# A two-layer graph network on one core: node steps placed otherwise, set-up and last banks rearranged, queues reordered

### What does this kernel compute?

```python
# layer 1: messages, node update, two layer norms
msg_in = concat([x[dst], x[src], edge_attr], axis=1)
messages = relu(msg_in @ W_m1 + b_m1) @ W_m2 + b_m2
aggregated = segment_sum(messages, dst, N)
updated = relu(concat([x, aggregated], 1) @ W_u1 + b_u1) @ W_u2 + b_u2
x1 = layernorm(x + (layernorm(x + updated) * gamma + beta))
# layer 2: two convolutions over the mean of the neighbours, one layer norm
agg(h) = segment_sum(h[src], dst, N) * inv_deg
h1 = relu(x1 @ W_self1 + agg(x1) @ W_neigh1 + b1)
out = layernorm(x1 + h1 @ W_self2 + agg(h1) @ W_neigh2 + b2)
```

### What does the change do?

It changes which turns have no node step, the place of the first node step and of the check that the edges are sorted in the set-up, adds twelve products of the identity with itself in two groups on TensorE (`turn`), gives the last second parts of the node steps four PSUM banks instead of two with their sums left in PSUM, and reorders the lists of the queues of all engines in the three phases.

```diff
-    WITHOUT = (9, 15, 24, 30, 33)
+    WITHOUT = (6, 9, 11, 15, 32)
+    WARM = 6, 6
...
         def bank_g(s):
-            return psG if s < G_WIDE else [psM[2], psG][(s - G_WIDE) % 2]
+            return psG if s < G_WIDE else [psM[2], psG, psM[0], psM[1]][(s - G_WIDE) % 4]
...
+        def rows_g(s):
+            return g_r[:, s % 2] if s < G_WIDE else bank_g(s)[:, :]
...
+            def turn(n):
+                for _ in range(n):
+                    mm(psM[0][:, 0:P], ident[:, :], ident[:, :], start=True, stop=True)
+
+            turn(WARM[0])
             pe.wait_ge(early_step, E_ROWS)
             tr(psE[1][:, 0:2 * EARLY], early_f[:, :], ident[0:2 * EARLY, 0:2 * EARLY]).then_inc(early_step, 1)
+            turn(WARM[1])
             pe.wait_ge(dense_step, D_ROWS)
             tr(psF[0][:, 0:6], vec_rows[:, :, :].rearrange("r h f -> r (h f)"), ident[0:6, 0:6]).then_inc(dense_step, 1)
-            pe.wait_ge(falls_step, L_LANES)
-            tr(psE[0][:, 0:P], falls_lane[:, :], ident[:, :]).then_inc(falls_step, 1)
...
             def f_u(s):
-                if s == 0:
-                    pe.wait_ge(dense_step, D_READY)
...
             def f_r(s):
+                if s == 0:
+                    pe.wait_ge(falls_step, L_LANES)
+                    tr(psE[0][:, 0:P], falls_lane[:, :], ident[:, :]).then_inc(falls_step, 1)
+                    pe.wait_ge(dense_step, D_READY)
                 pe.wait_ge(f_U_sb, count(s))
...
                 if s == G_WIDE:
                     pe.wait_ge(t_out_sb, NCH)
                 else:
-                    wait(pe, g_r_sb, count(s - (1 if s < G_WIDE else 2)))
+                    wait(pe, *(((g_r_sb, count(s - 1)) if s < G_WIDE else (g_r_sb, count(G_WIDE - 1)) if s < G_WIDE + 4 else
+                                (g_out_sb, count(s - 4)))))
...
             begin(0)
             index_columns()
+            edge_weights()
             for m in range(1, M1):
                 begin(m)
-            edge_weights()
+            message_weights()
```

ScalarE no longer waits for all of the node set-up before its first `f_xT_`, but ahead of `f_relu(0)`. VectorE makes the node set-up first and then the check of the order:

```diff
-            rd = lambda n: raw[:, n].rearrange("q a p -> q (a p)")
-            rf = lambda n: rowf[:, n].rearrange("q a p -> q (a p)")
-            dve.wait_ge(raw_in, 16 * 4)
-
-            after(V.tensor_tensor(falls[:, :], rd(2), rd(1), ALU.is_gt))
...
             dve.wait_ge(dense_step, D_COLS)
             V.tensor_tensor(rest_c[:, :], beta_c, bu2_c, ALU.subtract)
+            dve.wait_ge(dense_step, D_SHIFT)
+            V.tensor_tensor(bu1x_c[:, :], bu1_c, psF[1][:, 0:1], ALU.subtract).then_inc(dense_step, 1)
+
+            rd = lambda n: raw[:, n].rearrange("q a p -> q (a p)")
+            rf = lambda n: rowf[:, n].rearrange("q a p -> q (a p)")
+            dve.wait_ge(raw_in, 16 * 4)
+
+            after(V.tensor_tensor(falls[:, :], rd(2), rd(1), ALU.is_gt))
...
-                plus(g_r[:, s % 2], bank_g(s)[:, :], f_x1[:, s % 3], g_o_ps, g_r_sb, s)
+                plus(rows_g(s), bank_g(s)[:, :], f_x1[:, s % 3], g_o_ps, g_r_sb, s)
```

The reordered queues, for one phase the lists of TensorE and of SyncE's DMA queue; those of ScalarE and VectorE, and of phases 2 and 3, are permuted in the same manner:

```diff
             def stage1(m):
                 c = K1 * (m - M1)
-                dense(f_in, node_step(m))
+                edge(look1, c - 2)
                 edge(m_in, c)
                 edge(m_hid_, c - 1)
                 edge(n_yT, c - 2)
                 edge(look2, c - 2)
+                dense(f_in, node_step(m))
+                dense(g_in, node_step(m - 2))
                 edge(m_hid_, c)
                 edge(n_sc, c - 2)
                 dense(f_yT, node_step(m - 1))
                 edge(look1, c - 1)
-                dense(g_in, node_step(m - 2))
                 edge(m_u, c)
...
                 edge(m_in, c + 2)
-                edge(n_r, c - 1)
-                edge(look1, c + 1)
...
             def stage1(m):
                 c = K1 * (m - M1)
-                edge(load_same, c)
-                edge(store_cnt, c - 2)
-                edge(load_ea, c + 1)
+                edge(load_ea, c + 2)
+                edge(load_src, c + 1)
                 edge(store_x1, c - 3)
-                edge(store_cnt, c - 1)
-                edge(store_x1, c - 5)
-                edge(load_same, c - 1)
+                edge(load_same, c + 3)
+                edge(load_ea, c + 4)
+                edge(load_src, c + 3)
+                edge(store_x1, c - 1)
+                edge(load_same, c + 2)
+                dense(store_o, node_step(m - 3))
+                edge(store_cnt, c + 1)
                 dense(load_x, node_step(m + 2))
-                edge(load_src, c + 2)
-                dense(store_o, node_step(m - 3))
+                edge(store_cnt, c + 2)
```

More of the change, by code:

```diff
@@ L502, in stage1 @@
                 c = K1 * (m - M1)
-                edge(load_same, c)
-                edge(store_cnt, c - 2)
-                edge(load_ea, c + 1)
+                edge(load_ea, c + 2)
+                edge(load_src, c + 1)
                 edge(store_x1, c - 3)
-                edge(store_cnt, c - 1)
-                edge(store_x1, c - 5)
-                edge(load_same, c - 1)
+                edge(load_same, c + 3)
[5 more added lines that the diff above has]
+                edge(store_cnt, c + 1)
                 dense(load_x, node_step(m + 2))
-                edge(load_src, c + 2)
-                dense(store_o, node_step(m - 3))
+                edge(store_cnt, c + 2)
             def stage2(m):
                 c = K2 * (m - M2)
+                edge(store_h1, c - 2)
+                edge(store_h1, c - 3)
+                dense(load_x, node_step(m + 2))
                 edge(load_x1, c + 3)
[L517 to L520, removed]
+                edge(load_ql, c + 3)
                 dense(store_o, node_step(m - 3))
@@ L524, in stage3 @@
                 c = K3 * (m - M3)
+                edge(load_tx, c + 1)
+                dense(load_x, node_step(m + 2))
                 edge(load_h1, c + 1)
[L526 to L529, removed]
+                edge(load_tl, c + 2)
                 dense(store_o, node_step(m - 3))
+                edge(load_tx, c + 2)
             def rest(m):
@@ L743, in edge_weights, with message_weights @@
                 mm(psE[0][:, 0:1], w_m1[:, :], bu2_c, start=True, stop=True).then_inc(edge_w_ps, 1)
+            def message_weights():
                 pe.wait_ge(edge_w_sb, W_MSG)
@@ L959, in stage3 @@
                 dense(f_sc, node_step(m - 2))
+                edge(t_o, c - 3)
                 dense(f_u, node_step(m))
                 dense(g_o, node_step(m - 3))
-                edge(t_o, c - 3)
                 dense(f_yT, node_step(m - 1))
@@ L1005, in _ @@
             A(eps_root[:, :], eps_c[:, :], ACT.Sqrt)
-            act.wait_ge(dense_step, D_READY)
+            act.wait_ge(dense_step, D_COLS)
             def edge_weights():
@@ L1043, in f_relu @@
             def f_relu(s):
+                if s == 0:
+                    act.wait_ge(dense_step, D_READY)
                 wait(act, f_r_ps, count(s - 2))
@@ L1076, in g_sq_ @@
                 wait(act, g_var_sb, count(s - 2))
-                square(g_sq[:, s % 2], g_r[:, s % 2], g_r_sb, g_sq_sb, s)
+                square(g_sq[:, s % 2], rows_g(s), g_r_sb, g_sq_sb, s)
             def g_root(s):
@@ L1153, in stage1 @@
                 c = K1 * (m - M1)
-                edge(m_ea, c - 1)
                 edge(n_root1, c - 2)
                 edge(m_xT_, c)
+                edge(m_xT_, c - 1)
+                edge(l_cnt, c - 2)
                 edge(m_ea, c)
+                edge(n_yg_, c - 2)
                 dense(f_root1, node_step(m - 1))
[L1159 to L1162, removed]
                 edge(m_relu, c)
+                dense(f_yg_, node_step(m - 1))
                 edge(n_sq2_, c - 2)
-                dense(f_yg_, node_step(m - 1))
+                dense(f_xT_, node_step(m))
                 edge(l_cnt, c - 1)
                 edge(n_root2, c - 2)
-                dense(f_xT_, node_step(m))
-                edge(m_xT_, c - 1)
+                dense(g_sq_, node_step(m - 3))
                 edge(n_relu, c)
@@ L1176, in stage1 @@
                 edge(m_relu, c + 1)
+                edge(n_root1, c - 1)
+                dense(f_relu, node_step(m))
+                dense(g_root, node_step(m - 3))
+                edge(n_yg_, c)
+                edge(l_cnt, c)
+                dense(f_sq2_, node_step(m - 1))
                 dense(g_relu, node_step(m - 2))
[L1178 to L1181, removed]
                 edge(n_relu, c + 1)
@@ L1184, in stage1 @@
                 edge(n_root2, c)
+                edge(n_sq1_, c + 1)
                 dense(f_root2, node_step(m - 1))
-                edge(n_sq1_, c + 1)
                 dense(f_sq1_, node_step(m))
-                edge(n_root1, c - 1)
+                edge(m_ea, c + 2)
             def stage2(m):
                 c = K2 * (m - M2)
-                dense(f_sq1_, node_step(m - 1))
                 dense(g_sq_, node_step(m - 3))
@@ L1200, in stage2 @@
                 dense(g_relu, node_step(m - 2))
+                dense(g_root, node_step(m - 3))
```

(81 more changed lines are left out.)

### What did one profiled run look like?

How to read it: one execution, slowest core, us unless ns; L and a number is a source line. 1 busy time by engine, 2 the same in 40 slices (tenths; PEclk the granted TensorE clock), 3 DMA queues, 4 the chain that set the end, 5 groups by cost and what they waited for, 6 DMA issues and landing times.

```text
span 1365.5 us, 27335 instructions
## 1 busy us (share of the span) xinstructions
PE 1299.3 (95%) x9228; PEld 1085.4 (79%) x9228; DVE 1077.9 (79%) x2108; ACT 899.3 (66%) x1815; POOL 966.1 (71%) x992
## 2 busy tenths in 40 slices
PE   4899999999999999799999999999999999999991
PEld 3677777778877777688988997888888888888880
DVE  4677777777777777588777776999999988888882
ACT  2366666666666666465666666777777777777771
POOL 6777777777777770567777762777777777777775
PEclk9799999999999999899999999999999999999996
DMA  5244444444444442367777774866676633333321
GB/s 154 71 105 103 105 116 119 113 105 113 106 101 103 118 129 62 100 171 198 185 206 203 188 188 124 197 175 180 174 179 174 179 87 95 100 97 101 97 87 41
DMA packets 298663, 179.18 MB, mean 131 GB/s; under 512 B 233379, under 2 KB 237805, under 8 KB 298503
## 3 DMA queue, kind: packets, MB, share of 16 engines
q1 hardware_dynamic: 265703, 144.78, 38.6%
q0 software_dynamic: 31424, 30.95, 9.9%
q10 hardware_dynamic: 1396, 1.68, 0.3%
HBM read 120.32 MB, written 60.01 MB: 132 GB/s over the span
## 4 chain that ended last, share of the span: by engine, by line
PE 91%; DVE 4%; ACT 1%; issue 1%; POOL 1%; DMA 1%; SPq 0%; DVEq 0%; ACTq 0%
PE psF L759 15%; PE psM L759 11%; PE psE L759 10%; PE psM L752 7%; PE psG L801 5%; PE psG L759 5%; PE psF L752 5%; PE psF L775 5%; PE psM L824 3%; PE psM L826 3%; PE psM L833 3%; PE psE L853 3%; PE psM L834 3%; PE psG L752 3%; PE psE L897 2%; PE psM L897 1%
## 5 line engine op out<-in xcount | busy, mean ns | idle before, releaser
L629 POOL DMA_INDIRECT er<-in_x,edges x376 | 361.7, 962 | 117.5 <-issue 112.5
L629 POOL DMA_INDIRECT er<-x_rows,rows x196 | 191.8, 979 | 112.7 <-issue 56.4
L629 POOL DMA_INDIRECT er<-h_rows,rows x196 | 194.4, 992 | 88.1 <-issue 59.4
L711 POOL DMA_INDIRECT out_rows<-held,edges x196 | 200.1, 1021 | 59.7 <-issue 59.4
L1445 DVE TENSOR_TENSOR_SCAN psM<-same,psM 64x512 f32<-64x512 f32 x98 | 125.0, 1275 | 12.0 <-ACT late L1017 6.1
L759 PE MATMUL psM<-bd_c,held 128*128 128x128 f32 x784 | 126.2, 277 | 0.1
L759 PE MATMUL psF<-bd_u,f_U 128*128 128x128 f32 x632 | 123.6, 278 | 0.8 <-ACT f_U L1029 0.8
L759 PE MATMUL psF<-bd_c,f_xT 128*128 128x128 f32 x632 | 123.2, 277 | 0.0
L1387 DVE TENSOR_REDUCE n_var<-held 128x8 f32<-128x512 f32 x98 | 66.1, 676 | 61.5 <-ACT held L1033 61.3
L759 PEld LDWEIGHTS psM<-bd_c,held 128*128 128x128 f32 x784 | 107.1, 192 | 8.9 <-DVE held L1399 4.1
L1037 ACT ACTIVATE f_std<-f_var,eps_c 128x8 f32<-128x8 f32 x196 | 58.0, 296 | 76.2 <-DVE f_var L1387 71.9
(11 more groups left out here) (231 smaller groups left out, 3631.2 us busy)
## 6 DMA issues: line engine op xcount, KB each, us to landing
xd<-in_x SPq DMA_DIRECT2D x98, 256.0 KB
out_rows<-g_out SPq DMA_DIRECT2D x98, 256.0 KB, 2.1
held<-src_line SPq DMA_DIRECT2D x49, 256.0 KB, 3.7
x_rows<-held SPq DMA_DIRECT2D x98, 128.0 KB
same<-same_line SPq DMA_DIRECT2D x98, 128.0 KB
inv<-inv_line SPq DMA_DIRECT2D x98, 128.0 KB
h_rows<-late SPq DMA_DIRECT2D x98, 128.0 KB
same<-same_line SPq DMA_DIRECT2D x49, 130.0 KB
```

Source lines behind the costliest of these rows:

```text
L629: pool.indirect_dma_start(into, None, table, bass.IndirectOffsetOnAxis(index, 0)).then_inc(s, 16)
L711: pool.indirect_dma_start(out, bass.IndirectOffsetOnAxis(edges[:, SIDX, t:t + 1], 0), held[:, t * H:(t + 1) * H], None, bounds_check=bound ...
```

### How fast was the old version?

| | before |
|---|---|
| median of 3 runs | 1366.35 us (1365.27 to 1366.46) |
| profiled execution, its own time | 1367.17 us |
| its span in the profile | 1365.5 us |
| TensorE matmul busy | 1299.3 us (95%) |
| VectorE busy | 1077.9 us (79%) |
| ScalarE busy | 899.3 us (66%) |
| GpSimd busy | 966.1 us (71%) |
| GpSimd idle before the first gather of phase 2 | 46.9 us |
| GpSimd idle before the first gather of phase 3 | 28.7 us |
| GpSimd idle, waiting for TensorE to free a gather buffer | 14.5 us in 17 waits |

### What happened to the run time?

The kernel now needs 0.7% less time.

The changed kernel took 1357.62 us (median of 4 runs, 1355.34 to 1358.55) against 1366.4 us for the kernel before: ratio 0.993, 95% interval 0.9919 to 0.9942, faster by 8.8 us.

What follows compares the result with a forecast made beforehand. The prediction took GpSimd's issues and TensorE to share the bound: the time is when h1_rows have landed, set by TensorE, plus about 523 us. Moved node steps -5 and set-up -5 gave 1356.5 us, range 1346 to 1366.

Steps and rivals of the forecast that it cites:

- The time is the landing of the second layer's rows plus 523 us: Last two phases: GpSimd's 392 issues run without a wait, so time is when h1_rows have landed plus about 523 us.
- The four banks and the sums in PSUM change nothing: End of the kernel: no gain, as TensorE has no wait between 1100 and 1320 us and GpSimd has scatters until 1356.
- The set-up gives about 5 us, through TensorE's queue: Set-up: first node step starts some 4 us earlier and runs at the faster rate, about 5 us reaching the end.
- Two node steps moved out of the first phase into the second give 5 us: First phase loses 13.7 us of work, ending at 541 instead of 556; second gains about 10; together -5 us.
- counter-case: First phase stays bound by GpSimd, its gathers perhaps starting later; moved node steps paid in full, 1372 us; slower given 0.13.
- two terms: Whole kernel: -5 us from the two moved node steps and -5 us from the set-up, giving 1356.5 us.

### Why the time was foretold rightly, and its reason only half

**The cause of the measured 8.8 us.** The time is set by the later of two chains. One is GpSimd's row of indirect DMAs: the start of the second layer's gathers, 392 issues, and 10.1 us behind the start of the last one. The other is TensorE's last product plus about 20.4 us, in which the last node step's sum is scaled and stored and the last four scatters, which wait for that store, are issued. In the kernel before GpSimd's chain was the later: the span ended at 1365.5 us, 26.6 behind TensorE's last product, where 20.4 would have done. The change shortened GpSimd's chain until it no longer counted (it would have ended near 1346 us: started 6.1 us earlier, with 6.3 us less spent in the gathers and 6.8 less in the scatters), and moved TensorE's last product from 1338.9 to 1333.3 us; the span is 6.2 + 5.6 = 11.8 us shorter in the traces, the medians 8.8. TensorE's part comes in the main from the set-up: alone it moved that product to 1333.2 and took 6.6 us off the time, and in the changed kernel with the old set-up the product stood at 1337.5. That kernel was the slowest of the four with one part undone, by 3 to 4 us, though its ratio to the kernel before (0.993) is no worse than the changed kernel's own. So how much the set-up is worth beside the other parts isn't settled by these runs. The margin of 6.2 us was removed by more than one part: sums in PSUM alone took 5.8 us off.

**"The time is the landing of the second layer's rows plus 523 us."** Here the prediction took GpSimd's row for the only limit. That was right for the kernel before and failed for the one after. The stretch became 517.1 us and now holds 8.0 us of waits for the dense output. Without these GpSimd would have ended near 1346 us. The forecast also took the cost of an issue as fixed, at the mean it had before (992 and 1021 ns); it became 960 and 986. In the traces the gathers of the second layer were forecast to start 10 us earlier and started 6.1 earlier, and the stretch behind, forecast as unchanged, became 5.7 us shorter.

**"The four banks and the sums in PSUM change nothing."** This step was wrong. It was argued from TensorE, which indeed waited for nothing in the stretch named, and from the scatters that GpSimd still had to issue behind it. But those scatters are what became cheaper. The effect is on GpSimd: with both operands of VectorE's scaling product in SBUF, an issue that starts shortly behind it takes 1.23 to 1.47 us instead of 0.94 (gather) or 0.98 (scatter). With the sums in PSUM alone, 1 scatter was long instead of 20, their mean fell from 1021 to 984 ns, and the kernel took 1361.8 us against 1367.5. That run changed the number of banks together with the place of the sums; that it is the place is read from the long issues in the traces and was not tried by itself.

**"The set-up gives about 5 us, through TensorE's queue."** Right as a part by itself. Alone it gave 6.6 us: the first node step's products start 3.7 us earlier and at about twice the rate, the lead is 7.2 us at VectorE's first message scan and still 7.2 at the end of phase 1, and the second layer's gathers start 4.7 us earlier. In the changed kernel that lead did not reach the end of phase 1: there the first gather of phase 2 starts at 544.0 us with the new set-up and at 543.6 with the old. How much of it comes from the added products and how much from the changed order was not tried. The clock is no plain witness: the slow products and the fast ones stand in stretches whose granted clock reads 1.00, the higher level of 2.4 GHz, though the durations differ by a factor near two.

**"Two node steps moved out of the first phase into the second give 5 us."** The direction holds only when this part stands alone: phase 1 shorter by 11.7 us (15 forecast), phase 2 longer by 9.1 (10 forecast), 2.5 us left in the trace, 2.0 in the median. Beside the other parts it gives nothing: with the old list put back, the second layer's gathers start at 834.9 us instead of 836.6. The lead from the set-up and the lighter turns overlap: phase 1 then runs up against its own gathers, the last of which is issued at 503 to 509 us in every variant. In the changed kernel TensorE waits for gathered rows 4.2 us in 5 waits between 300 and 545 us, in the kernel before not once. The gathers are not the whole of it, since with the old orders phase 1 ended at 537.9 us, 6 us earlier, with its last gather at the same place. Why the new orders end it later stays open. The forecast's counter-case had phase 1 bound by the gathers because they would start later; they began at 15.12 us instead of 15.43, so its reason failed, though part of its effect came.

**The new orders, to which the forecast gave no term.** Alone they took 3.2 us off, the sum of two opposite effects: the gathers of phase 3 became 5.0 us shorter, since VectorE's scaling product met 11 of them instead of 21, but those gathers began 3.5 us later and TensorE's last product came 4.3 us later. With the old orders put back the changed kernel took 0.991 of the time before, no more than with the new ones (0.993; the intervals overlap).

**The sum.** The forecast of 10 us was made of two terms; the four parts alone are worth 5.8 + 6.6 + 2.0 + 3.2 = 17.6 us, and only 8.8 arrive together: the parts overlap in phase 1, and at the end TensorE's chain takes over. That the forecast lies 1.1 us from the measured time is in part luck, from opposite faults: too much for the moved node steps (5 us, against 2.0 alone and none beside the others), nothing for the PSUM sums (5.8 us alone), and no second chain to cap the gain.

### What carries over to other kernels?

Where two chains end close together, write down the end of each, here TensorE's last product plus its tail and the row of DMA issues, and price a part by both; parts that each pay alone don't add up, and undoing one then shows nothing. Look at the spread of the durations in a row of GpSimd issues and not only at their mean: one long gather in eight pointed to a VectorE product with two SBUF operands, and moving one of them to PSUM took 19 of 20 long scatters away. Where an engine has no wait, an edit of its banks can still pay on another engine.

### What did the runs show of the hardware?

- An indirect DMA issue on GpSimd that starts 0.05 to 0.40 us behind the start of a VectorE 128x512 tensor_tensor with both inputs in SBUF takes 1.13 to 1.48 us instead of 0.94 to 0.98 (247 of 247 cases in ten traces), and ends about 1.5 us behind the start of that product. With one input in PSUM the issue keeps its 0.98 us (50 of 50, all scatters). Of 46 issues that started less than 0.05 us behind a product with both inputs in SBUF only 13 were lengthened, and none that started ahead of it was. VectorE's product took about 0.69 us in either case (0.63 to 0.76).
- The effect locks in. In the gathers of phase 3 of the kernel before the long gathers stood at 903.51, 913.92, 924.35, 934.77 us and so on, 10.4 us or eight issues apart, once in each turn; with the new orders they stood 31.6 us apart in most places.
- TensorE ran its first products in the kernel before at half the later rate (16 of them in 3.80 us against 1.79), though the rows of that stretch show a granted clock of 1.00; a granted clock of 0.50 appears only from 33 us on.
